# The first four row gathers of a factorization-machine tower hold one and a half steps each, and ScalarE makes all first copies of T

**Trace summary.** One profiled execution on the slowest core, in us unless ns is written; L12 is line 12 of the kernel. 1 busy time (PEld: TensorE's weight loads), 2 busy tenths in 40 slices (PEclk: granted clock), 3 DMA queues, 4 the chain that ended last, 5 costly groups with the idle time before them and its releaser, 6 DMA issues.

```text
span 85.9 us, 3194 instructions; the slowest of 8 cores (81.6 to 85.9 us)
## 1 busy us (share of the span) xinstructions
PE 77.1 (90%) x1243; PEld 63.6 (74%) x1243; DVE 57.0 (66%) x91; ACT 37.6 (44%) x107; POOL 26.8 (31%) x30
## 2 busy tenths in 40 slices
PE   1995966996998999999999799999999999999961
PEld 1441546772897686889998599889999999989950
DVE  3735858936999969499977877898988606200030
ACT  4200802402787733566642488258465338030140
POOL 3187750674580383700746301820000000000000
PEclk9999999999999999999999999999999999999999
DMA  0960110011000000069620175116545000000000
GB/s 3 271 172 22 26 28 0 8 28 28 4 22 14 4 21 15 14 164 265 217 51 1 28 210 154 44 20 210 183 128 149 0 0 0 4 8 0 8 0 4
DMA packets 3042, 5.42 MB, mean 63 GB/s; under 512 B 934, under 2 KB 1472, under 8 KB 3028
## 3 DMA queue, kind: packets, MB, share of 16 engines
q1 hardware_dynamic: 2180, 4.13, 16.5%
q0 software_dynamic: 704, 0.64, 3.7%
q10 hardware_dynamic: 144, 0.46, 1.8%
HBM read 5.22 MB, written 0.00 MB: 61 GB/s over the span
## 4 chain that ended last, share of the span: by engine, by line
PE 68%; DVE 10%; issue 8%; DMA 5%; another core or an unknown queue 3%; POOL 2%; ACT 1%; DVEq 0%; ACTq 0%; POOLq 0%
PE banks L366 31%; PE banks L389 22%; DVE products L654 7%; PE banks L472 6%; PE banks L414 5%; DMA rows<-table,row_sb 3%; DMA ids_sb<-ids 2%; PE banks L334 2%; PE banks L456 2%; POOL rows L305 1%; PE banks L486 1%; DVE products L702 1%; DVE cyclic L697 1%; DVE products L704 1%
## 5 line engine op out<-in xcount | busy, mean ns | idle before, releaser
L366 PE MATMUL banks<-diagonal,products 128*64 128x80 f32 (+1 forms) x832 | 33.7, 236 | 2.6 <-issue 1.3
L366 PEld LDWEIGHTS banks<-diagonal,products 128*64 128x64 f32 (+1 forms) x832 | 29.6, 134 | 7.7 <-issue 6.8
L305 POOL DMA_INDIRECT rows<-table,row_sb x22 | 25.8, 1173 | 27.2 <-PE banks L366 16.8
L670 DVE TENSOR_TENSOR t_low<-banks,t_high 128x320 fp32r<-128x320 f32 x36 | 16.6, 487 | 9.2 <-ACT t_high L537 7.2
L537 ACT ACTIVATE t_high<-banks 128x320 fp32r<-128x320 f32 x36 | 15.3, 437 | 14.0 <-PE banks L366 12.4
L664 DVE TENSOR_TENSOR products<-cyclic 128x1638 f32<-128x1638 f32 x10 | 18.6, 1856 | 0.0
L389 PE MATMUL banks<-t_high,w_high 128*128 128x320 f32 (+1 forms) x42 | 13.8, 329 | 0.1
L389 PE MATMUL banks<-t_high,w_low 128*128 128x320 f32 (+1 forms) x42 | 12.9, 307 | 0.0
L389 PE MATMUL banks<-t_low,w_high 128*128 128x320 f32 x36 | 11.1, 307 | 0.0
L654 DVE TENSOR_TENSOR products<-cyclic 128x819 f32<-128x819 f32 x11 | 10.4, 1011 | 0.2
L414 PE MATMUL banks<-t_first,w_sum 128*128 128x320 f32 (+1 forms) x28 | 8.5, 442 | 0.7 <-issue 0.7
(11 more groups left out here) (55 smaller groups left out, 44.7 us busy)
## 6 DMA issues: line engine op xcount, KB each, us to landing
w_sb<-w SPq DMA_DIRECT2D x4, 448.0 KB
top_sb<-top SPq DMA_DIRECT2D x4, 256.0 KB, 2.8
w_part<-pairs_b ACTq DMA_DIRECT2D x1, 448.0 KB
w_part<-pairs_a SPq DMA_DIRECT2D x1, 448.0 KB
w_sb<-w SPq DMA_DIRECT2D x1, 384.0 KB
rows<-table,row_sb POOLq DMA_INDIRECT x22
w_sb<-w SPq DMA_DIRECT2D x1, 320.0 KB
top_dense<-top SPq DMA_DIRECT2D x1, 32.0 KB, 2.7
```

The costliest lines, as they stand in the source:

```text
L305: pool.indirect_dma_start(rows[0:n, m, DIM * q:DIM * (q + 1)], None, table, bass.IndirectOffsetOnAxis(ap=row_sb[0:n, 2 * m + q:2 * m + q + ...
L366: last = nc.tensor.matmul(t_bank[row:row + count, col:col + STEP_COLS], products[:, step % RING, pair:pair + count], diagonal[:, step, :], ...
L670: nc.vector.tensor_tensor(t_low[u % 2][:, c, :], t_bank_of(u, c)[:, 0:COLS], t_high[u % 2][:, c, :], ALU.subtract).then_inc(low_kept, 1)
```

**Old kernel.**

- three timed runs: 86.65, 87.77, 87.76 us, median 87.76
- the profiled execution's own time: 87.49 us
- span of its slowest core (core 5): 85.9 us
- spans of cores 0 to 3: 81.6, 82.3, 82.2, 82.0 us
- spans of cores 4 to 7: 83.5, 85.9, 83.8, 85.5 us
- mean granted TensorE clock: 1.000 on seven cores, 0.995 on core 7
- PE busy: 77.1 us, 90% of the span
- VectorE busy: 57.0 us, 66%
- ScalarE busy: 37.6 us, 44%
- GpSimd busy: 26.8 us, 31%

**Reference program.**

```python
e = jnp.stack([tbl_0[ids[:, 0]], ..., tbl_38[ids[:, 38]]], axis=1)   # 512 x 39 x 64
h = jnp.einsum('bid,bjd,ijh->bhd', e, e, W0)                          # 512 x 128 x 64
h2 = jnp.einsum('bid,bjd,ijh->bhd', e, h, W1)
z = jnp.concatenate([h, h2], axis=1).sum(axis=-1)                     # 512 x 256
h = jnp.concatenate([z, dense_ctx], axis=1)                           # 512 x 272
h = jnp.maximum(h @ W_top1 + b_top1, 0.0)                             # 512 x 512
h = jnp.maximum(h @ W_top2 + b_top2, 0.0)                             # 512 x 256
y = h @ W_top3
```

**Modification.** The first two gather sets (two DMAs for three steps each) become four sets of one DMA each: sets 0 and 2 hold both samples of one step and one sample of the next, and sets 1 and 3 the rest, so that after set 0 one step is whole, after set 1 three, after set 2 four, after set 3 six. Each is turned by two matmuls with columns of the identity, one per sample, the first three ahead of or between T of step 0 and the fourth before T of steps 1 and 2. The remaining gathers keep their size; the third, fourth and fifth pair wait for one, four and six products, the sixth for 8 blocks of T instead of the first g. ScalarE spreads the first four sets and makes all whole-chunk copies of T of quad 0 in four instructions; VectorE had three of those copies and two of the spreads, and keeps the spread of the first full set, which is now turned after the fourth chunk of the first g. The W0 loads and their sum are made in two parts (chunks 0 to 2, then the rest after the products of step 3), and ScalarE's rounding of W0 comes later. ScalarE fills `diagonal` from `cyclic` and no longer from the turn's bank.

```diff
@@ -43,6 +43,7 @@
 STEPS = SAMPLES // 2
 TRIO = 3
 TRIOS = -(-STEPS // TRIO)
+SETS = TRIOS + 2
 SHIFTS = FEATURES // 2 + 1
 PAIRS = FEATURES * SHIFTS
 PRODUCTS = PAIRS + FEATURES
@@ -63,25 +64,40 @@
 T_BANKS = 5
 GROUPS = ((0, 3), (3, CHUNKS))
 FIRST_ORDER = (5, 0, 1, 2, 3, 4)
-TURNS = {(1, 0): 3, (1, 3): 4, (2, 0): 5, (3, 0): 6, (3, 3): 7, (4, 3): 8, (5, 0): 9, (6, 0): 10}
+TURNS = {(1, 3): 6, (2, 0): 7, (3, 0): 8, (3, 3): 9, (4, 3): 10, (5, 0): 11, (6, 0): 12}
 STARTERS = 3
 PLAIN = 2
 FIRST_SHIFTS = 10
 FIRST_CHUNKS = FEATURES * FIRST_SHIFTS // 128
 MULTIPLY_AFTER = {2: (0, 3), 3: (0, 3), 4: (0, 3), 5: (0, 3), 6: (0, 3), 7: ()}
-GATHER_AFTER_PRODUCTS = {3: 4, 4: 6}
-GATHER_AFTER_G = {5: 1}
-GATHER_AFTER_T = {6: 17, 7: 21, 8: 28, 9: 31, 10: 38}
+GATHER_AFTER_PRODUCTS = {2: 1, 3: 4, 4: 6}
+GATHER_AFTER_T = {5: 8, 6: 17, 7: 21, 8: 28, 9: 31, 10: 38}
 LOAD_AFTER = (22, 24, 25, 34, 36, 41, 43, 44, 46, 48)
-FIRST_COPIES = ((5,), (0, 1))
-DVE_COPIES = (2, 3, 4)
-DVE_SPREADS = (1, 2)
+FIRST_COPIES = ((5,), (0, 1), (2, 3), (4,))
+DVE_SPREADS = (4,)
+PACKED = 4
 W1_PARTS = ((0, 7), (7, 14), (14, 21), (21, 28), (28, 34), (34, FEATURES))
 WARM_UPS = 4
+W0_SPLIT = 3
+
+
+def first_of(m):
+
+    return (0, 1, 3, 4)[m] if m < PACKED else TRIO * (m - 2)
 
 
 def steps_of(m):
-    return min(TRIO, STEPS - TRIO * m)
+    return (1, 2, 1, 2)[m] if m < PACKED else min(TRIO, STEPS - first_of(m))
+
+
+def set_of(step):
+    return max(m for m in range(SETS) if first_of(m) <= step)
+
+
+def packed(q, m):
+
+    count = (2, 1)[q] if m % 2 == 0 else (1, 2)[q]
+    return slice(0, FEATURES * count) if q == 0 else slice(FEATURES * (TRIO - count), FEATURES * TRIO)
 
 
 def ap_of(base, offset, axes):
...
@@ -229,11 +242,17 @@
             return (low_kept, WHOLE * (u - PLAIN) + c + 1) if c < WHOLE else (tail_kept, u + 1)
 
         def turned_rows(m):
-            return turn_bank[:, 0:steps_of(m) * FEATURES].rearrange("p (t f) -> p t f", f=FEATURES)
+
+            skipped = first_of(m) % TRIO if m < PACKED else 0
+            columns_of = slice(skipped * FEATURES, (skipped + steps_of(m)) * FEATURES)
+            return turn_bank[:, columns_of].rearrange("p (t f) -> p t f", f=FEATURES)
+
+        def cyclic_count(m):
+            return m + 1 - sum(d < m for d in DVE_SPREADS)
 
         def cyclic_parts(m):
 
-            out = cyclic[:, :].rearrange("p (s f) -> p s f", f=CYCLE)[:, TRIO * m:TRIO * m + steps_of(m)]
+            out = cyclic[:, :].rearrange("p (s f) -> p s f", f=CYCLE)[:, first_of(m):first_of(m) + steps_of(m)]
             return turned_rows(m), out[:, :, 0:FEATURES], out[:, :, FEATURES:CYCLE]
 
         def pair_factors(step):
@@ -255,7 +274,8 @@
         @block.sync
         def _(sp):
             sp.dma_start(ids_sb[:, :, :], ids).then_inc(ids_loaded, 16)
-            sp.dma_start(w0_parts[0][:, :, :], pairs_a).then_inc(w0_loaded, 16)
+            sp.dma_start(w0_parts[0][:, 0:W0_SPLIT, :], pairs_a[:, 0:W0_SPLIT, :]).then_inc(w0_loaded[0], 16)
+            sp.dma_start(w0_parts[0][:, W0_SPLIT:, :], pairs_a[:, W0_SPLIT:, :]).then_inc(w0_loaded[1], 16)
 
             for (lo, hi), after in zip(W1_PARTS, LOAD_AFTER):
 
@@ -290,22 +310,24 @@
             pool.tensor_tensor(row_sb[:, :], ids_sb[:, 0, :], ids_sb[:, 1, :], ALU.add).then_inc(rows_known, 1)
 
             pool.wait_ge(rows_known, 1)
-            for m in range(TRIOS):
+            for m in range(PACKED):
+                pool.indirect_dma_start(
+                    rows[:, m // 2, DIM * (m % 2):DIM * (m % 2 + 1)], None, table,
+                    bass.IndirectOffsetOnAxis(ap=row_sb[:, m:m + 1], axis=0),
+                ).then_inc(gathered[m], 16)
+            for m in range(2, TRIOS):
                 if m in GATHER_AFTER_PRODUCTS:
 
                     pool.wait_ge(products_ready, GATHER_AFTER_PRODUCTS[m])
-                if m in GATHER_AFTER_G:
-
-                    pool.wait_ge(g_done, GATHER_AFTER_G[m])
                 if m in GATHER_AFTER_T:
 
                     pool.wait_ge(t_done, GATHER_AFTER_T[m])
-                n = steps_of(m) * FEATURES
+                n = steps_of(m + 2) * FEATURES
                 for q in range(2):
                     pool.indirect_dma_start(
                         rows[0:n, m, DIM * q:DIM * (q + 1)], None, table,
                         bass.IndirectOffsetOnAxis(ap=row_sb[0:n, 2 * m + q:2 * m + q + 1], axis=0),
-                    ).then_inc(gathered[m], 16)
+                    ).then_inc(gathered[m + 2], 16)
 
         @block.tensor
         def _(pe):
@@ -323,15 +345,26 @@
             def turn(m):
 
 
-                pe.wait_ge(gathered[m], 32)
-                if m >= 1 and m - 1 not in DVE_SPREADS:
-
-                    pe.wait_ge(diagonal_ready, m)
+                pe.wait_ge(gathered[m], 16 if m < PACKED else 32)
                 if m - 1 in DVE_SPREADS:
 
                     pe.wait_ge(early_cyclic, DVE_SPREADS.index(m - 1) + 1)
-                n = steps_of(m) * FEATURES
-                nc.tensor.transpose(turn_bank[:, 0:n], rows[0:n, m, :], ident[0:n, 0:n]).then_inc(turned, 1)
+                elif m >= 1:
+
+                    pe.wait_ge(cyclic_ready, cyclic_count(m - 1))
+                if m >= PACKED:
+                    n = steps_of(m) * FEATURES
+                    nc.tensor.transpose(turn_bank[:, 0:n], rows[0:n, m - 2, :], ident[0:n, 0:n]).then_inc(turned, 1)
+                    return
+                for q in range(2):
+
+                    cols = packed(q, m)
+                    count = cols.stop - cols.start
+                    to = 0 if m % 2 == 0 else FEATURES * (TRIO - count // FEATURES)
+                    last = nc.tensor.matmul(turn_bank[DIM * q:DIM * (q + 1), to:to + count],
+                                            rows[:, m // 2, DIM * (m % 2):DIM * (m % 2 + 1)],
+                                            ident[0:TRIO * FEATURES, cols], start=True, stop=True)
+                last.then_inc(turned, 1)
 
             def take_t(u, chunks, steps):
 
...
@@ -417,17 +450,20 @@
                     last.then_inc(g_done, 1)
 
             turn(0)
-            warm_up(1)
             warm_up(1, 2)
+            turn(1)
+            warm_up(1, 2)
+            turn(2)
             take_t(0, range(WHOLE), (0,))
-            turn(1)
+            turn(3)
             take_t(0, range(WHOLE), (1, 2))
             take_t(0, FIRST_ORDER, (3,))
             take_t(0, (WHOLE,), range(QUAD))
-            turn(2)
             for c in range(CHUNKS):
                 take_first_g(0, c)
-            turn(TURNS[1, 0])
+                if c == 3:
+                    turn(4)
+            turn(5)
             take_t(1, range(*GROUPS[0]), range(QUAD))
             for c in range(*GROUPS[1]):
                 take_t(1, (c,), range(QUAD))
...
@@ -512,11 +549,14 @@
 
             def spread_diagonal(m):
 
-                x = cyclic_parts(m)[1] if m in DVE_SPREADS else turned_rows(m)
-                steps = slice(TRIO * m, TRIO * m + steps_of(m))
+                x = cyclic_parts(m)[1]
+                steps = slice(first_of(m), first_of(m) + steps_of(m))
                 if m in DVE_SPREADS:
 
                     act.wait_ge(early_cyclic, DVE_SPREADS.index(m) + 1)
+                else:
+
+                    act.wait_ge(cyclic_ready, cyclic_count(m))
                 if m == 0:
 
                     act.wait_ge(diagonal_set, 1)
@@ -564,10 +604,9 @@
                                    ACT.Copy).then_inc(g_kept, 1)
 
             spread(0)
-
-            act.wait_ge(w0_summed, 1)
-            act.activation(w0_high[:, :, :], w0_sum[:, :, :], ACT.Copy).then_inc(w0_high_ready, 1)
-            spread_diagonal(1)
+            spread(1)
+            spread(2)
+            spread(3)
             for chunks in FIRST_COPIES:
 
                 act.wait_ge(t_done, FIRST_ORDER.index(chunks[-1]) + 1)
@@ -575,8 +614,11 @@
                     act.activation(t_first[0][:, chunks[0]:chunks[-1] + 1, :], t_bank_pair(*chunks), ACT.Copy).then_inc(high_kept, 1)
                 else:
                     act.activation(t_first[0][:, chunks[0], :], g_bank[:, 0:COLS], ACT.Copy).then_inc(high_kept, 1)
-            spread_diagonal(2)
-            spread(TURNS[1, 0])
+            spread_diagonal(4)
+
+            act.wait_ge(w0_summed, 1)
+            act.activation(w0_high[:, :, :], w0_sum[:, :, :], ACT.Copy).then_inc(w0_high_ready, 1)
+            spread(5)
             keep_g(0)
             for u in range(1, QUADS):
                 for start, end in GROUPS:
...
@@ -627,26 +669,25 @@
             nc.vector.tensor_scalar(tail_sign[:, :], minus_low[:, :], 2.0, 1.0, ALU.mult, ALU.add).then_inc(signs_set, 1)
 
 
-            dve.wait_ge(w0_loaded, 32)
-            nc.vector.tensor_tensor(w0_sum[:, :, :], w0_parts[0][:, :, :], w0_parts[1][:, :, :], ALU.add).then_inc(w0_added, 1)
-
-            dve.wait_ge(w0_added, 1)
-            dve.wait_ge(signs_set, 2 + QUAD)
```

(78 more changed lines are left out.)

**Forecast.** The prediction took the slowest core's dependency chain to bound the first 27 us and TensorE everything after. From 87.8 us it took 0.6 us for the opening and 1.4 us for unexplained waits: 85.8 us, range 84.0 to 87.6.

**After the run.** The kernel now needs 1.5% more time.

The change made the kernel slower: a median of 88.97 us (six runs, 88.36 to 93.84) against 87.43 us before (six runs, 86.65 to 87.77); the ratio is 1.0154, 95% interval 1.0091 to 1.0217. Ratios leave out runs over 1.5% above the fastest of their kernel and runs in which one die was over 1% longer at a lower TensorE clock; of the change that leaves four runs, 88.36 to 89.20 us, in each of which core 7 took longest (spans of 86.6 to 87.4 us).

The account below looks back on a forecast made before the run.

Parts of the forecast that it names:

- With one gather enough, it can start up to 1.45 us earlier: First turn, in the opening: waits for one gather, not two; up to 1.45 us earlier, about 1.0 after warm-up matmuls.
- The next products wait for the turn of the first full set: Opening: turn behind the first g's fourth chunk, near 16.5 to 17 us; six products start near 17, not 17.61.
- the gain of 0.6 us: Opening on an undisturbed core: what remains of the earlier start after the products' wait, about 0.6 us.
- Half of two unexplained waits of 1.12 and 1.70 us: Slowest core's VectorE chain: slack before the full set's spread can absorb one wait without releaser; half counted, 1.4 us.
- Everything after is bound by TensorE and moves with it.: After the opening: TensorE sets the pace, so the opening's gains of 0.6 and 1.4 us carry to the end.
- The strongest way to slower: ScalarE queues four spreads and all copies; first g slips 1.5 us, unexplained waits stay: 89.3 us; slower by over 2%: 0.05.

**Why the prediction was wrong.**

The prediction was 85.8 us (84.0 to 87.6), faster; the kernel took 88.97 us in the median against 87.43 us, and by the ratio it was slower by 1.5% (0.9 to 2.2%).

The main cause is the new release times of the gathers, which the prediction did not price at all: it put the gathers behind the opening at nothing. They cost in two ways.

First, the sixth pair of gathers now waits for 8 blocks of T and not for the first g. On core 2 GpSimd began it at 21.41 us, and its turn could run at 26.03 us, 4.6 us later; TensorE had come to that turn 0.77 us sooner. On all eight cores that turn waited 0.50 to 1.85 us, where it waited for nothing before. With this line alone in the kernel before, the turn waited 0.87 to 1.86 us on all cores and the time was 87.95 to 89.77 us against 87.64 us; the lower two of the four runs are 0.8 us above it in the mean. With the line alone taken back out of the change, the spans of cores 0 to 3 fell from 83.3 to 82.3 us in the median, 82.1 us being their span before.

Second, the third to fifth pairs now run nearly without a gap from 10.4 to 19.7 us on core 7, where GpSimd paused from 11.9 to 15.5 us before. While gathers run, some cores issue the small matmuls of T in groups of one to ten instructions with gaps of 0.2 to 0.5 us. T of the first quad took 7.97 us on core 7 of the change and 6.39 us before. Bunching the gathers of the kernel before in the same manner gave 92.35 us against 87.93 us (a fall of the clock on two or three cores is in it), with T of the first quad at 7.1 to 10.8 us on the four cores held up and 5.1 to 5.3 us on the others. On core 7, which set the time in the profiled run, the two add up: T of the second quad began 1.64 us later than before (a fall of the clock behind the hold-up is in it), the turn waited 0.50 us, and the span grew by 1.9 us, from 85.5 to 87.4. How the 1.5% divides between the two over all runs is not settled: with the late pair's wait taken out of the change the lowest of six runs was 89.52 us, with T of the second quad held up as well on three of cores 4 to 7; with its gathers spaced too the time was 89.97 us, ratio 1.0267, because the hold-up moved to T of the second quad. With the gathers ahead of the sixth pair spaced and the late pair kept, the lowest of four runs, the only one at full clock throughout, took 86.81 us against 87.69 us.

The release times do not explain every core. On core 5 the gathers ran as densely (10.83 to 19.44 us), yet T of the first quad took 5.73 us against 6.43 before, and the first g of the second quad began 0.53 us sooner than before; the core then lost 1.8 us, with waits of 0.51 and 1.43 us for the eighth and tenth pair of gathers, whose release the change left alone. What made these late is open.

The steps of the prediction, in order:

- "With one gather enough, it can start up to 1.45 us earlier", about 1.0 us of it left by the warm-ups. Wrong in size. On core 5 the first turn began at 8.10 us with one gather and at 8.18 us with two, and 0.80 us of the wait was for the gather. The first gather was issued at 4.19 us, while the loads of W0 filled the DMA engines (9 and 6 tenths of their time in the second and third fortieth of that core's span, two tenths or less in the next twelve). The prediction took the 2.43 us from issue to landing of the second gather, the later one, for the first as well; from the first's issue to its turn it took 3.9 us. On six other cores the first turn waited for no gather and began as the warm-up matmuls ended, at 7.62 to 8.52 us; over the eight cores it came 0.2 us sooner in the mean (8.16 against 8.38). The Trainium skill (Trainium Kernel Development and Optimization, Key Constraints) says that DMAs issued from SP, ACT and POOL queues all run on the same 16 engines and interleave; the trace agrees with it, as from 3 to 9 us on core 5 the two queues of loads took 28% and 30% of the engines' time and the gathers 8%.
- The next products wait for the turn of the first full set, which was put behind the fourth chunk of the first g. Right in mechanism and short in size: that turn was put at 16.5 to 17 us and the products near 17 us; on core 2, where T was not held up, the turn ran at 17.03 us and the products began at 17.91 us, 0.14 us sooner than before, and on core 1 at 18.74 us, 1.13 us later. The copies taken off VectorE, 1.27 us, became a wait of 1.47 us on core 1 and 1.42 us on core 2. With the late pair's wait taken out, the first g of the second quad began at 25.72 us in the mean of cores 0 to 3, against 25.57 us before: the gain of 0.6 us did not exist there.
- Half of two unexplained waits of 1.12 and 1.70 us on the slowest core would vanish in new slack, 1.4 us. Not on the core that sets the time. On core 5, from which they were read, the products after them did begin 1.57 us sooner (19.45 against 21.02 us); whether the new slack did it, no run separates. On core 7 they began 1.13 us later (22.04 against 20.91). Such waits stood on the slowest cores in the time in which gathers run; the change gave that time more gathers, and on core 7 ScalarE waited 3.06 us with no releaser before its fourth spread.
- "Everything after is bound by TensorE and moves with it." Wrong for the one thing after it whose release the change moved, the sixth pair, at whose turn TensorE waited 0.50 to 1.85 us on every core. The strongest way to slower was looked for elsewhere, in a queue on ScalarE that would make the first g slip by 1.5 us and give 89.3 us. That this is near the measured time is luck: ScalarE's copies held the first g up by 0.31 us on core 2, where it began 1.19 us sooner than before, and on core 7 it did slip by 1.5 us, but because T before it was issued in pieces.

**What to carry to other kernels.**

A prefetch has two ends: when its release is tied to another event, count from that event through issue and landing (4.6 us here) to the moment its user arrives, on the fastest core as well as the slowest. A transfer released earlier is not free either: a train of gathers beside a stage of many small matmuls cost core 7 more here than the stage it was to feed gained, and the time is that of the core that suffers most. When an opening is to be made shorter, look first at whether its first transfer lands any earlier beside the bulk loads, and whether something else, here the warm-ups, then sets its start.

**What the runs showed of the hardware.**

While indirect gathers ran, some cores of a chip held up TensorE, ScalarE and VectorE at once, with no releaser in the program: TensorE got on by one to ten small matmul instructions between gaps of 0.2 to 0.5 us. On one chip it was cores 5 and 7 (and, less, 4 and 6), on the other cores 0 to 3; the remaining cores ran the same program nearly without gaps. In one run, with bunched gathers, a core held up and one not held up moved the same 23 GB/s from 12 to 16 us, while TensorE was busy for 2.69 and 3.59 of these 4 us.

The gaps stand at full granted clock, and on some cores the clock falls after them: on core 7 of the change it was 1.00 from 12 to 16 us, with TensorE busy for 2.30 of the 4 us, and 0.57 from 16 to 20 us, when it was busy all the time. From 17 to 19 us it was 0.50, the lower of its two levels (1.2 and 2.4 GHz), and from 20 us on 1.00 again. With the gathers of the kernel before bunched, one core with such gaps kept 1.00 over its whole span. The rows of core 7 (start:end us, length, busy us, instructions, granted clock, DMA share, GB/s):

```profile
12.00:16.00 4.00, 2.30 (x36) 1.00 0.13 27
16.00:20.00 4.00, 4.00 (x44) 0.57 0.06 15
```

The first g of core 7, 8 instructions, then took 3.27 us from 18.05 us; on core 2 the same 8 took 2.39 us.

What the engines lacked in those gaps stays open. The Trainium skill (Runtime: NRT & Kernel Launch, Instruction fetch mechanics) says that an engine's instructions are refilled in blocks of 16 KiB by a DMA queue of its own, mostly hidden. From 13 to 16 us, when core 7 had four of its gaps, the trace has one instruction packet of 0.02 MB, so a gap every few instructions is not one such block each. Core 1 of the same run, which had no such gaps, has one packet from 10 to 18 us, as core 7 has. No run here shows more.
